# Routing scores and the diagonal term computed with the small matrix as the stationary operand

### Which function is being tuned?

```python
router_logits = jnp.einsum('td,ed->te', xf, router_w)        # E = 8, d = 128
router_probs = jax.nn.sigmoid(router_logits)
top_w, sel = jax.lax.top_k(router_probs, 2)
...
state = (1.0 - wt)[..., None] * state + kt[..., None] * vt[..., None, :]
out = jnp.einsum('bhd,bhde->bhe', rt, state)
```

### Which lines change?

Before, the routing scores and the diagonal were computed with 128 tokens loaded as the stationary operand and a small matrix (8 or 2 columns) streamed, four times a lane; scores came out with tokens on partitions. Now the small matrix, padded to 32 columns, is loaded, and 128 tokens are streamed against it: the four products of a lane write to four quarters of 32 partitions of one 128x128 block. ScalarE applies the sigmoid to the whole 128x128 block instead of 128x32. VectorE transposes the block in squares of 32x32, which puts tokens back on partitions (the tokens of a tile are streamed in the order that this needs). For routing one copy of 128x32 into `probs` and one more wait between steps are added on VectorE; for the diagonal the transpose reads PSUM, VectorE waits for it, and the predicated copy into `a_diag` reads SBUF instead of PSUM.

```diff
 LEVELS = 7
+Q = 32
 E, W = 8, 128
...
-EARLY = {"WxT": P, "Ww": P, "WvT0": P, "Wo": P, "ident": P, "Wk0": P, "Wr0": P, "routerT": E,
-         "head_cols": NH, "ln_g": 1, "ln_b": 1, "bw": 1, "bq": 1, "mu_r": 1, "mu_k": 1}
+EARLY = {"WxT": P, "Ww": P, "WvT0": P, "Wo": P, "ident": P, "Wk0": P, "Wr0": P, "routerT": Q,
+         "head_cols": Q, "ln_g": 1, "ln_b": 1, "bw": 1, "bq": 1, "mu_r": 1, "mu_k": 1}
 LATE = {"level_mask": LEVELS * HS, "w2": E * P, "WqT": P, "WkvT": 2 * P, "fWrT": P,
...
         probs = lanes("probs", [P, TILES, 16])
+        probsT = lanes("probsT", [P, P])
+        probs_q = lanes("probs_q", [P, TILES, Q])
+        diag_q = lanes("diag_q", [P, TILES, Q])
         top = lanes("top", [P, TILES, E])
...
                  "rstd1", "rstd2", "s2", "sig0", "sig1", "tot_level", "x1", "xk", "xn", "xnT_hi", "xnT_lo",
-                 "xn1T", "xn1", "xr", "zn"]
+                 "xn1T", "diag_q", "xn1", "xr", "zn"]
         done = {n: sems(n + "_done") for n in names}
...
+            def quarter_products(name, g, weight, tokT):
+
+                tokens = tokT[:].rearrange("p (j q t) -> p q j t", j=TILES, q=P // Q) 
+                for q in range(P // Q):
+                    last = mm(at(name, g)[q * Q:(q + 1) * Q, 0:P], weight, tokens[:, q], start=True, stop=True)
+                fills(last, g, name)
+
             def route(i, g):
                 drained(pe, i, g, "xnT")
                 writable(pe, i, g, "route")
-                for j in range(TILES):
-                    last = mm(at("route", g)[:, j * E:(j + 1) * E], xnT[g][:, j * P:(j + 1) * P], WT["routerT"][:],
-                              start=True, stop=True)
-                fills(last, g, "route")
+                quarter_products("route", g, WT["routerT"][:], xnT[g])
             def diag(i, g):
                 ready(pe, i, g, "rk")
                 writable(pe, i, g, "diag")
-                for j in range(TILES):
-                    last = mm(at("diag", g)[:, j * NH:(j + 1) * NH], rk[g][:, j * P:(j + 1) * P],
-                              WT["head_cols"][:], start=True, stop=True)
-                fills(last, g, "diag")
+                quarter_products("diag", g, WT["head_cols"][:], rk[g])
...
                     full(act, i, g, "route")
-                    drains(af(probs[g][:, :, 0:E], at("route", g)[:, 0:TILES * E].rearrange(
-                        "p (j e) -> p j e", e=E), ACT.Sigmoid), g, "route")
+                    drains(af(probsT[g][:], at("route", g)[:, 0:P], ACT.Sigmoid), g, "route")
                 for g in both:
...
-        DVE_STEPS, DVE_FRONT_STEPS = LANES * 8, LANES * 5 + 7
+        DVE_STEPS, DVE_FRONT_STEPS = LANES * 8, LANES * 5 + 8
...
                     drained(dve, i, g, "route")
-                    stand_alone(dve)
+                    last = nc.vector.transpose(probs_q[g][:].rearrange("p j q -> p (j q)"), probsT[g][:])
+                front_step(i, last)
+                stand_alone(dve)
+                for g in both:
+                    nc.vector.tensor_copy(probs[g][:, :, 0:E], probs_q[g][:, :, 0:E])
                     for j in range(TILES):
-                        last = nc.vector.max(top[g][:, j, :], probs[g][:, j, 0:E])
+                        last = nc.vector.max(top[g][:, j, :], probs_q[g][:, j, 0:E])
                 front_step(i, last)
...
                 full(dve, i, g, "diag")
-                d = at("diag", g)[:, 0:TILES * NH].unsqueeze(2).to_broadcast([P, TILES * NH, P])
-                m = WT["ident"][:].bitcast(U32).unsqueeze(1).to_broadcast([P, TILES * NH, P])
+                nc.vector.transpose(diag_q[g][:].rearrange("p j q -> p (j q)"), at("diag", g)[:, 0:P]
+                                    ).then_inc(done["diag_q"][g], 1)
+                ready(dve, i, g, "diag_q")
+                d = diag_q[g][:, :, 0:NH].unsqueeze(3).to_broadcast([P, TILES, NH, P])
+                m = WT["ident"][:].bitcast(U32).unsqueeze(1).unsqueeze(1).to_broadcast([P, TILES, NH, P])
                 stand_alone(dve)
-                ins = nc.vector.copy_predicated(a_diag[g][:].rearrange("p j h t -> p (j h) t"), m, d)
+                ins = nc.vector.copy_predicated(a_diag[g][:], m, d)
                 drains(ins, g, "diag")
...
         "Wk0": a["L0_attn_Wk"], "Wr0": a["L0_attn_Wr"],
-        "routerT": a["L0_ffn_router_w"].T, "w1": a["L0_ffn_w1"],
+        "routerT": np.pad(a["L0_ffn_router_w"].T, ((0, 0), (0, Q - E))), "w1": a["L0_ffn_w1"],
         "w2": a["L0_ffn_w2"].reshape(E, W, P).transpose(1, 0, 2),
...
         "ident": np.eye(P, dtype=f), "level_mask": np.concatenate(masks, axis=1),
-        "head_cols": (t[:, None] // HS == np.arange(NH)[None, :]).astype(f),
+        "head_cols": (t[:, None] // HS == np.arange(Q)[None, :]).astype(f),
         "block_mask": (t[:, None] // AD == t[None, :] // AD).astype(f),
         "head_mask": (t[:, None] // AD == np.arange(AH)[None, :]).astype(f),
     }
```

### What does the profiler show before the change?

How to read it: one execution, slowest core, us unless ns; L and a number is a source line. 1 busy time by engine, 2 the same in 40 slices (tenths; PEclk the granted TensorE clock), 3 DMA queues, 4 the chain that set the end, 5 groups by cost and what they waited for, 6 DMA issues and landing times. The chain is left out here.

```text
span 667.7 us, 13541 instructions
## 1 busy us (share of the span) xinstructions
PE 623.3 (93%) x4198; PEld 545.7 (82%) x4198; DVE 553.4 (83%) x1524; ACT 373.1 (56%) x766; POOL 346.1 (52%) x383
## 2 busy tenths in 40 slices
PE   4979999999999999999999999999999999999690
PEld 4669978899788988899788987899788997899570
DVE  5579398987999799997999879997999978698645
ACT  4526566546846667356756468366664567525351
POOL 5664156652594436743675525844466535654205
PEclk9979999999999999999999999999999999999895
DMA  7144014312054033311244130530242301450101
GB/s 242 35 138 116 1 32 129 88 41 74 24 151 101 0 94 86 104 63 33 61 128 102 24 94 16 141 96 14 80 113 80 62 31 33 127 123 5 32 1 32
DMA packets 47452, 49.22 MB, mean 74 GB/s; under 512 B 5952, under 2 KB 30528, under 8 KB 47296
## 3 DMA queue, kind: packets, MB, share of 16 engines
q1 hardware_dynamic: 47424, 48.89, 26.7%
HBM read 44.42 MB, written 4.46 MB: 73 GB/s over the span
## 5 line engine op out<-in xcount | busy, mean ns | idle before, releaser
L632 ACT ACTIVATE act_sq<-u 128x512 f32<-128x512 f32 x128 | 77.0, 626 | 155.5 <-DVE u L869 118.5
L1186 POOL TENSOR_TENSOR kF<-kF,tot 128x256 f32<-128x256 f32 x96 | 82.5, 871 | 106.2 <-PE bank_c L422 105.5
L445 PEld LDWEIGHTS bank_y<-late,act_sq 128*128 128x128 f32 x1024 | 124.2, 192 | 5.5
L445 PE MATMUL bank_y<-late,act_sq 128*128 128x128 f32 x1024 | 124.6, 275 | 0.0
L422 PE MATMUL bank_c<-rF,kF 128*128 128x128 f32 x896 | 113.5, 280 | 9.0 <-issue 4.6
L422 PEld LDWEIGHTS bank_c<-rF,kF 128*128 128x128 f32 x896 | 106.9, 194 | 12.0 <-issue 11.9
L869 DVE SCALAR_TENSOR_TENSOR u<-bank_h,cw_b 128x512 f32<-128x512 f32 x128 | 83.7, 684 | 15.7 <-PE bank_h L438 15.1
L860 DVE TENSOR_TENSOR rF<-rF,tot 128x512 f32<-128x512 f32 x96 | 74.1, 794 | 11.4 <-PE bank_c L422 11.0
L846 DVE COPY_PREDICATED a_diag<-late,bank_c 128x512 f32<-128x512 uint32 x80 | 71.3, 963 | 0.0
L1157 POOL TENSOR_TENSOR rs<-ve,minus_half 128x4 f32<-128x4 f32 x32 | 32.5, 1017 | 57.5 <-DVE ve L828 57.5
L436 PE MATMUL bank_h<-xnT_hi,w_hi 128*128 128x512 f32 x128 | 58.1, 454 | 0.6
(11 more groups left out here) (154 smaller groups left out, 1407.0 us busy)
## 6 DMA issues: line engine op xcount, KB each, us to landing
cw_b<-cw_rows SPq DMA_DIRECT2D x128, 256.0 KB, 4.3
x_in<-x SPq DMA_DIRECT2D x16, 256.0 KB, 3.2
x_res<-x SPq DMA_DIRECT2D x16, 256.0 KB, 3.1
out<-o_out SPq DMA_DIRECT2D x16, 256.0 KB, 2.3
late<-in_late SPq DMA_DIRECT2D x1, 1192.0 KB, 8.6
cw_rows<-rootT SPq DMA_DIRECT2D x64, 4.0 KB, 1.4
vw<-in_w SPq DMA_DIRECT2D x1, 512.0 KB, 6.6
early<-in_early SPq DMA_DIRECT2D x1, 456.0 KB, 5.9
```

Of the source, the lines that this page charges most:

```text
L445: last = mm(at("moe", g)[:, j * P:(j + 1) * P], act_sq[g][:, j * P:(j + 1) * P], w2[:, e, :], start=(e == 0 and j == 0), stop=(e == E - 1) ...
L632: af(act_sq[g][:], u[g][:], ACT.Square).then_inc(done["act_sq"][g], 1)
L1186: tt(left, left, pairs(g, l)[:, :, 1:2].to_broadcast([P, G // (2 * half), half]), ALU.mult).then_inc(done["kF_level"][g], 1)
```

### How long did it take before?

| | before |
|---|---|
| time, median of 3 (us) | 667.45 (667.01 to 669.61) |
| the profiled execution's own time (us) | 669.54 |
| span in the profile (us) | 667.7 |
| PE busy (us, share, instructions) | 623.3, 93%, 4198 |
| DVE busy | 553.4, 83%, 1524 |
| ACT busy | 373.1, 56%, 766 |
| POOL busy | 346.1, 52%, 383 |

### Did it help?

The kernel needs nearly the same time, 0.28% more.

| | before | after |
|---|---|---|
| time, median (us) | 667.96 (20 runs) | 670.06 (20 runs) |
| ratio after / before | | 1.0028 (95%: 1.0017 to 1.0040) |
| profiled execution: own time, span (us) | 669.54, 667.7 | 669.81, 668.0 |
| PE / DVE / POOL busy (us) | 623.3 / 553.4 / 346.1 | 607.9 / 566.0 / 355.9 |
| one steady turn, from one routing product to the next (us) | 77.33 | 77.83 |

TensorE has 15 us less to do, and the kernel is 0.28% slower. A steady turn grew by 0.50 us (the mean of four turns, from the starts of the routing products in the two traces). The spans differ by only 0.3 us, where the medians differ by 2.1: the six turns between the second routing product and the last one are 2.8 us longer together, the last turn is 0.7 us shorter, and the first turn with its start-up was 1.8 us shorter in this profile.

A forecast was written before the change was run, and what follows sets the result against it. TensorE, busy 93% of the span, was taken as the bound; its 1.4 us gain would be lost behind VectorE's 1.6 us, costing 1.0 us a turn, partly recovered. Net about 0.1 us over seven turns gave 668 us, range 659 to 677.

The forecast's parts named there:

- TensorE saves 1.4 us a turn: Routing and diagonal products between two mains: faster 32-column weight loads and overlapping quarters save 1.4 of 3.7 us a turn.
- The estimate of 2.1 us: Same products on TensorE: gain a turn if the skill page's 2.38x for three column tiles applied.
- The diagonal's share of it counts: Diagonal products on TensorE, 1.84 us a turn before: their saving was included in the 1.4 us a turn.
- VectorE pays 0.8 us for routing and 0.8 for the diagonal: VectorE between two mains: added transposes and waits, plus copies for routing, cost 1.6 us a turn in all.
- the prediction allowed 0.9: VectorE's recovery: its 0.5 us of waiting for TensorE, and small operations held less by GpSimd when they come later.
- The bank that the next expert needs is where TensorE would lose, behind 0.6 us of slack: End of VectorE's tail: bank freed at 427.69, wanted near 428.3 us; VectorE's 1.6 us would cost 1.0 us a turn.
- The predicated copy may be held itself: VectorE's predicated copy (1.31 us), now reading SBUF, may itself be held: 674 us; slower by over 0.5% had chance 0.37.
- The 674 us given for that case: Forecast kernel time if VectorE's predicated copy, now reading SBUF, is held itself.
- 0.1 us a turn over seven turns: Whole kernel: net effect after VectorE's cost and what comes back, about 0.1 us a turn, giving 668 us.

The follow-up runs named there:

- the routing half alone: Changed kernel with the diagonal as before the change (tokens loaded, predicated copy from PSUM, no transpose), timed beside the kernel before: 661.62 us, ratio 0.9919.
- the diagonal half alone: Changed kernel with routing as before the change; the diagonal keeps quarters, transpose and predicated copy from SBUF, timed beside the kernel before: 668.62 us, ratio 1.0009.

### Why was the prediction right, and where its steps failed?

The forecast of 668 us, no change within half a per cent, held: the kernel went from 667.96 to 670.06 us, by 0.28%. Its core was that TensorE's saving would be spent elsewhere, and that is so; the place and the agent were others. That the number held is in good part luck: a gain of 0.73 us and a loss of 1.23 us a turn nearly cancel, and the prediction had neither of the two.

**Main cause of the outcome.** The routing half gains 0.73 us a turn (77.33 to 76.60), and the diagonal half, put on top of it, loses 1.23. Of that loss 0.83 us is one operand: the predicated copy takes its data from SBUF where it took them from PSUM. With the transposed diagonal left in PSUM and all else as changed, the turn fell from 77.83 to 77.00 us and the kernel to 664.92 us; with the routing half alone it took 661.62 us, and with nothing added to that but a copy of the 128x8 result to SBUF and a wait for it, so that the predicated copy reads it there, 668.54 us. While a predicated copy with mask and data in SBUF runs, a GpSimd operation that begins beside it does not get on: of GpSimd's operations, `xnT_lo` takes 1.96 instead of 1.27 us and `rs_x` 2.23 instead of 1.64. The Trainium skill, SBUF — State Buffer, "Who interferes with whom", says that a VectorE instruction with two SBUF inputs contends with a GpSimd instruction that reads SBUF. The same page of the Trainium skill, "Summary: rules for kernel authors", has the second to issue block until the first finishes. The trace agrees for GpSimd: the first copy, begun at 414.92 us, ends at 416.23, and `xnT_lo`, begun at 415.37, ends at 417.33, 1.10 us after the copy. It does not agree the other way round: the second copy began inside a running `rs_x` and took its usual 1.31 us.

**Why that costs time although GpSimd is busy for 53% of the span.** From `xnT_lo` to `ysum` GpSimd works without a gap for 16 us, and VectorE's `rF` for level 1 is held until it is done: the first of the two operations, 0.68 us when unheld, takes 1.00 us before and 1.68 us after the change, and ends 0.55 us after `ysum` in both. In all six kernels (before, after and four variants between them) TensorE's level 2 starts 0.79 or 0.80 us after the end of `ysum`. So in this stretch the chain sets the time, and not TensorE, which the prediction took for the bound because it was busy for 93% of the span. The new routing starts the chain 0.86 us earlier, the two held operations lengthen it by 1.28 us, and the difference, 0.42 us, is most of the 0.50 us that a turn lost.

Step by step:

- *TensorE saves 1.4 us a turn.* Undersized: it saves 0.88 on routing and 1.12 on the diagonal, 2.0 us in all, with bounds of nothing and 2.8 us. The estimate of 2.1 us by the Trainium skill's page TensorE: Matmul & The Clock Gate, "Packing small matmuls", was close, though its figure is for three tiles of 512 columns, and here there are four of 128.
- *The diagonal's share of it counts.* It failed. The second `k_tok` product, which follows the diagonal, starts 23.20 us after routing with the new diagonal and with the old one alike, held by ScalarE's ReLU, and GpSimd's `xnT_lo`, which waits for ScalarE too, starts 20.58 us after routing in both; with the diagonal half alone the turn was 77.50 us against 77.33.
- *VectorE pays 0.8 us for routing and 0.8 for the diagonal.* The diagonal measured 0.92 (two transposes of 0.31 with two waits of 0.15). Routing's stretch, from the end of the second norm to the first shift, grew by 1.27: the new copies take 1034 ns in the mean and the `den` operation 955, held by GpSimd (each ends 0.02 to 0.04 us after one of its operations). The gap subtraction, once 1006 ns, takes 185: in this stretch the stalls only moved to earlier operations. Further on VectorE got back more than 2 us, where the prediction allowed 0.9: of two held operations in the second lane's statistics (1.11 and 1.20 us) one was left (1.04 us), and the `rF` of level 0, begun 0.75 us later, ends 0.07 us earlier.
- *The bank that the next expert needs is where TensorE would lose, behind 0.6 us of slack.* It failed. The slack was added up wrongly: 1.25 us for one lane's expert is about the sum of its three products' durations (0.48, 0.39 and 0.40), which overlap. From start to start it is 0.78 us, so the second lane's expert began at 427.84 us, 0.15 us after the bank was free. The hand-over did not come later all the same: VectorE frees the bank at 427.50 us, before the 427.69 of the kernel before, and the first expert starts 0.25 us earlier against routing (32.09 against 32.34 us). The loss came later, at level 2: 1.27 us of wait where there had been 0.62.
- *The predicated copy may be held itself.* The operand was the right one and the direction wrong: the copy takes 1332 ns in the mean (1304 before) and GpSimd was held. The 674 us given for that case assumed the price on VectorE; the price fell on the chain that VectorE waits for.
- *0.1 us a turn over seven turns.* It measured 0.50 us a turn in the steady turns, and the last turn was 0.7 us shorter.

The remaining 0.40 us between the transposed diagonal in PSUM (77.00) and the old diagonal (76.60), both with the new routing, goes with a chain longer by 0.39 us. That is GpSimd's `tot`, 2.08 against 1.68 us for the two, beside a VectorE multiply with two inputs in SBUF that had come later by 0.4. That last link is read from the traces and was not tried by itself.

### What carries over to other kernels?

Swapping a small matrix into the stationary place and sending four products to four quarters of the partitions made TensorE's part two to three times as quick (1.70 to 0.82 and 0.58 us); look first at which engine the saved time hands on to, since ScalarE's fixed order made one of the two savings worthless. When an operand moves from PSUM to SBUF, count the inputs that the VectorE instruction then has in SBUF and look at what GpSimd does beside it: the instruction that moved may show no change, and the neighbour pays. An engine at half its span can still set the time where it runs one stretch without a gap; find it by a distance that stays fixed over several versions of the kernel, from its end to the start of what waits for it, as the 0.79 us here.

### What did the runs show of the hardware that was not expected?

- Sixteen float32 matmuls of 128 columns with weights of 32 columns, written to four quarters, held TensorE for 0.58 us (0.036 us each) from start to start; sixteen with 128 tokens loaded and 2 columns streamed took 1.70 us. What is owed to the shorter weights and what to overlap was not separated.
- A GpSimd operation and a VectorE operation do not hold each other for all of their durations: the second predicated copy began at 419.57 us, inside an `rs_x` that ran from 418.52 to 420.15, and neither was longer (1.31 and 1.63 us); the next `rs_x`, begun at 420.12 inside the copy, took 2.23 us. In the kernel with the diagonal half alone the copy began 0.63 us into an `rs_x` (418.24 against 417.61 us) and took 1.32 us.
